# Gated linear attention and a low-rank feed-forward layer on eight cores: other numbers and places of zero products in the front

### What does this kernel compute?

```python
# x: (4, 1024, 256); _layernorm over the last axis
def gla(x, Wq, Wk, Wv, Wg, gk_w1, gk_w2, gk_b2, g_norm_w, Wo):    # 4 heads, dk 64, dv 128
    q, k, v = x @ Wq, x @ Wk, x @ Wv
    gk = log_sigmoid(x @ gk_w1 @ gk_w2 + gk_b2) / 16.0
    # per chunk, with b = cumsum(gk), state H:
    #   qg = q * exp(b) * scale;  kg = k * exp(-b)
    #   o = qg @ H + (qg @ kg.T * causal) @ v
    #   H = exp(b_last).T * H + (k * exp(b_last - b)).T @ v
    o_n = o / sqrt(mean(o * o) + EPS) * g_norm_w
    g = x @ Wg
    return (o_n * g * sigmoid(g)) @ Wo

x = x + gla(_layernorm(x), ...)
x = x + gelu(_layernorm(x) @ U1 @ V1 + b1) @ U2 @ V2 + b2
```

### What does the change do?

The zeros ahead of the spread product go from 7 to 9. Those ahead of the first transposition go from 3 to 1 + 2 + 2, with a wait for the first prefix tile's moments (`mv_done`) and one for the first inverse deviations (`rstd_done`) between them. Behind the first transposition there are 4 instead of 3. In the second half, 4 stand behind the transposition and 3 behind the first projection, where there were none.

```diff
             pe.wait_ge(zeros_done, 1)
-            warm_up(7)
+            warm_up(9)
             pe.wait_ge(consts, 2)
             spread_w2()
-            warm_up(3)
+            warm_up(1)
+            pe.wait_ge(mv_done[PRE], 1)
+            warm_up(2)
+            pe.wait_ge(rstd_done[PRE], 1)
+            warm_up(2)
             transpose_tokens(PRE, 0)
-            warm_up(3)
+            warm_up(4)
 
             project_T_high("wk", PRE, KPRE_BANK, 0)
             gate_low(PRE, 0)
             project_T_rest("wk", PRE, KPRE_BANK, 0)
             transpose_tokens(PRE, 1)
+            warm_up(4)
             project_T_high("wk", PRE, KPRE_BANK, 1)
+            warm_up(3)
             gate_low(PRE, 1)
             project_T_rest("wk", PRE, KPRE_BANK, 1)
             transpose_tokens(OWN, 0)
```

### What did one profiled run look like?

One profiled execution on the slowest core, in us unless ns is written; L12 is line 12 of the kernel. 1 busy time (PEld: TensorE's weight loads), 2 busy tenths in 40 slices (PEclk: granted clock), 3 DMA queues, 4 the chain that ended last, 5 costly groups with the idle time before them and its releaser, 6 DMA issues.

```text
span 75.0 us, 1443 instructions; the slowest of 8 cores (74.4 to 75.0 us)
## 1 busy us (share of the span) xinstructions
PE 69.2 (92%) x530; PEld 57.8 (77%) x530; DVE 45.9 (61%) x116; ACT 39.5 (53%) x97; POOL 32.2 (43%) x55
## 2 busy tenths in 40 slices
PE   4999995799999999999999999999997998999940
PEld 4959993778989888998998999889985593585520
DVE  1843899859950799793298700789977454030460
ACT  0715303796669659985500319985284129749100
POOL 5640594460079904965920004991069319000000
PEclk9999999999999999999999999999999999999999
DMA  0849998993000000000000000000000000000123
GB/s 3 205 116 203 332 347 275 361 348 110 9 0 0 0 4 0 0 0 9 9 0 0 0 0 9 0 0 0 0 0 0 0 0 0 9 0 0 44 99 137
DMA packets 3063, 4.93 MB, mean 66 GB/s; under 512 B 480, under 2 KB 1904, under 8 KB 3056
## 3 DMA queue, kind: packets, MB, share of 16 engines
q1 hardware_dynamic: 2880, 4.79, 20.6%
q10 hardware_dynamic: 176, 0.05, 0.4%
HBM read 4.31 MB, written 0.52 MB: 64 GB/s over the span
## 4 chain that ended last, share of the span: by engine, by line
PE 68%; DVE 11%; DMA 7%; POOL 3%; ACT 2%; issue 2%; SPq 2%
PE bank L744 10%; DMA x_pre<-x_pre_dram 7%; PE bank L909 5%; PE bank L692 5%; PE bank L832 5%; PE bank L918 5%; PE bank L694 5%; PE bank L693 5%; PE bank L790 4%; PE bank L926 3%; PE bank L845 3%; PE bank L808 3%; PE bank L722 2%; PE bank L777 2%; PE bank L875 2%
## 5 line engine op out<-in xcount | busy, mean ns | idle before, releaser
L931 PE MATMUL bank<-zeros 128*128 128x128 f32 x26 | 6.5, 433 | 1.1 <-POOL zeros L261 1.1
L620 DVE SCALAR_TENSOR_TENSOR gate<-bank,rrms,gate 128x128 f32<-128x128 f32 x16 | 4.5, 343 | 4.5 <-POOL rrms L324 4.4
L931 PEld LDWEIGHTS bank<-zeros 128*128 128x128 f32 x26 | 5.8, 330 | 1.7 <-POOL zeros L261 1.1
L369 ACT ACTIVATE gate<-bank 128x512 f32<-128x512 f32 x4 | 2.4, 597 | 6.3 <-PE bank L694 6.3
L378 ACT ACTIVATE hidden<-bank 128x128 f32<-128x128 f32 x16 | 4.2, 288 | 2.3 <-PE bank L845 2.3
L396 ACT ACTIVATE soft<-bank,pack 128x256 f32<-128x256 f32 x8 | 3.2, 477 | 2.9 <-PE bank L909 2.9
L280 POOL TENSOR_TENSOR wv_lo<-wv,wv_hi 128x1024 fp32r<-128x1024 f32 x1 | 2.8, 2773 | 4.5 <-ACT wv_hi L401 4.5
L909 PEld LDWEIGHTS bank<-pT,v 64*128 64x128 f32 x64 | 3.7, 188 | 0.7 <-DVE pT L642 0.4
L875 PE MATMUL bank<-wo,wg 128*128 128x256 f32 x16 | 4.3, 389 | 0.0
L322 POOL TENSOR_TENSOR meansq<-ssq,eps_sum 128x4 f32<-128x4 f32 x4 | 0.8, 202 | 7.9 <-ACT hidden L378 7.9
L324 POOL TENSOR_TENSOR rrms<-meansq,neg_half 128x4 f32<-128x4 f32 x4 | 4.0, 1010 | 0.3
(11 more groups left out here) (173 smaller groups left out, 203.8 us busy)
## 6 DMA issues: line engine op xcount, KB each, us to landing
x_pre<-x_pre_dram SPq DMA_DIRECT2D x4, 128.0 KB, 4.0
x_own<-x_own_dram SPq DMA_DIRECT2D x2, 256.0 KB, 6.2
wv<-wv_dram SPq DMA_DIRECT2D x1, 512.0 KB, 8.5
wg<-wg_dram SPq DMA_DIRECT2D x1, 512.0 KB, 9.2
wo<-wo_dram SPq DMA_DIRECT2D x1, 512.0 KB, 10.0
v<-v_dram SPq DMA_DIRECT2D x1, 512.0 KB, 10.0
out<-x_pre SPq DMA_DIRECT2D x4, 128.0 KB, 1.9
wk<-wk_dram SPq DMA_DIRECT2D x1, 256.0 KB, 4.3
```

Of the source, the lines that this page charges most:

```text
L620: yj = dve.scalar_tensor_tensor(out=y[:, j, e], in0=banks[SCORE_BANK[pair][hh]][:, i * dv:(i + 1) * dv], scalar=rrms[:, j, 2 * m + hh:2 * ...
L931: mm(banks[WARM_BANK][:, 0:P], zeros[:, :], zeros[:, :], start=True, stop=True)
```

### How fast was the old version?

| | before |
| --- | --- |
| time, median of 2 runs | 77.56 us (76.81 to 78.31) |
| profiled execution, own time | 76.75 us |
| its span (slowest core, core 6) | 75.0 us |
| spans of cores 0 to 7 | 74.9, 74.9, 74.9, 74.4, 74.9, 74.7, 75.0, 75.0 us |
| PE, PEld busy | 92%, 77% |
| DVE, ACT, POOL busy | 61%, 53%, 43% |
| granted TensorE clock, core 6 / core 7 / core 5 | 1.000 / 1.000 / 0.995 |
| chain that ended last | PE 68%, DVE 11%, DMA 7%, POOL 3% |

### Faster or slower?

Run time went up by 1.0%.

The changed kernel takes 77.95 us (median of 11 runs, 77.63 to 78.41), the kernel before 78.48 us (median of 10). The ratio is 1.0105, 95% interval 1.0065 to 1.0144, so the change makes the kernel about 0.8 us slower (1.05% of some 77 us), though its median over all executions is 0.53 us lower. Three later series gave 1.002 (0.998 to 1.006), 1.016 (1.006 to 1.026) and 1.006 (1.002 to 1.011).

What follows compares the result with a forecast made beforehand. The prefix tiles were taken as the bound: 5.31 us of waits for their load, then VectorE. Terms summed to -0.3 to +0.5 us, partly absorbed later, giving 76.8 us from the profiled 76.75 us, range 75.9 to 78.2 us.

Steps and rivals of the forecast that it cites:

- No visible difference: Whole kernel: likeliest outcome, 76.8 us after a profiled 76.75 us; chance of staying within 2% 0.78.
- The sum: Prefix stage: added zeros' delay against products given back by an earlier quick pace, -0.3 to +0.5 us, partly absorbed later.
- waits around the spread product: Slow cores, ahead of the first transposition: waits there take about 0.9 us of the eight added records' 1.9 us.
- The 0.53 us of wait for the normalized tile: Ahead of the first transposition: at the quick pace, this wait meets the zeros added there.
- the load would hide the delay: Slow cores, first half: VectorE runs later, but third and fourth tiles still wait for their load; 0.3 to 0.6 us delay.
- the quick pace come sooner: Cores quick only near 10 us: fewer pauses may give back 1.0 us of products, little of it on the chain.
- The seven products of the second half: Behind second-half transpositions: zeros of 0.9 and 0.65 us go into waits of 0.78 and 0.47 us; nothing to 0.2 us lost.
- The strongest way to the other side: Cores slow until 10 us: the transposition's whole delay and doubled zeros reach the end, 1.8 us later, about 78.6 us.
- A slowdown of over 2%: Whole kernel: the outcome of running slower by more than 2%, chance 0.10.

### Why was the prediction wrong?

**The outcome and its cause.** No visible difference was forecast, 76.8 us with 75.9 to 78.2 us; 77.95 us was measured, which lies in that range only because it was wide, and the kernel is 1.05% slower than the kernel before. Of the 1.15 us between forecast and time a part lies in the base: 76.75 us was a single execution, and the executions of the kernel before that the later ratios use have middle values of 77.06 to 77.47 us. The cause is the zero products ahead of the first transposition on cores whose TensorE is still at half pace when it comes to them. With the four products that stand behind the two waits taken out again, the ratio to the kernel before was 0.999 (0.994 to 1.005) where the whole change beside it had 1.006 (1.002 to 1.011), 0.62 us less. With four more instead, the time rose by 0.9 us to 78.90 us, ratio 1.026. With only the products ahead of the first transposition added, slow cores already ended at 75.7 to 76.1 us, where those of the kernel before ended at 74.7 to 75.0 us.

**The step that failed: how much of the added zeros would fill waits.** The sum took eight records as 1.9 us at the slow pace and gave 0.9 us of it back to waits around the spread product, so that the first transposition would begin near 8.0 us instead of 6.94 us. There was nothing to give back. On a slow core of the changed kernel it began at 8.64 us, 1.70 us later. The spread product began at 5.20 us instead of 4.35 us, 0.85 us for the two products ahead of it, and took as long as before, 1.15 us to the next record (5.50 less 4.35 us, 6.35 less 5.20 us). The zeros behind it took 2.29 us instead of 1.44 us, another 0.85 us. What had been taken for waits around the spread product were 0.23 and 0.65 us of idle time in the rows of the weight loads (PEld), while the matrix products ran on. Core 6 of the kernel before:

```profile
4.35 0.50 PEld L713 LDWEIGHTS bank<-w,spread 16*128 16x128 f32 x2 [0.23 <-issue]
5.50 1.35 PEld L931 LDWEIGHTS bank<-zeros 128*128 128x128 f32 x6 [0.65 <-issue]
```

```profile
4.35 1.22 PE L713 MATMUL bank<-w,spread 16*128 16x256 f32 x2
...
11.02 0.71 PE L706 MATMUL bank<-ident,xn_pre 128*128 128x128 f32 x4
...
14.71 1.03 PE L706 MATMUL bank<-ident,xn_own 128*128 128x128 f32 x8
```

From 1.06 us to the transposition such a core had no idle time to fill. The 0.53 us of wait for the normalized tile belonged to the quick cores; cores at half pace had none.

**The second step that failed: that the load would hide the delay.** The prediction expected only 0.3 to 0.6 us of delay there, because the third and fourth tiles wait for their load and VectorE anyway. Slow cores of the changed kernel came to the second transposition at 12.22 us, where the three slow cores of the kernel before came at 10.5 to 11.0 us, and to their own tiles at 15.76 to 15.91 us instead of 14.25 to 14.71 us. The chain of waits on such a core had nothing from 1.06 to 20 us but TensorE's own list, with 46% to 48% in the zeros; the load had dropped out of it. The end moved from 74.7 to 75.0 us to 75.9 to 76.2 us. The later stages gave back hardly anything: between own tiles' transposition and end lay 60.1 us (75.9 less 15.8) as against 60.3 us (75.0 less 14.7). Nor did the quick pace come sooner on such cores, which the prediction had set against the delay: the slow pace still reached past 8.93 us before (four records of the projection in 0.80 to 1.20 us instead of 0.71 us) and past 9.49 us after (eight of zeros in 1.16 to 1.61 us instead of 1.06 us).

**Why cores differ, and why one profile misled.** In the profiled execution all eight cores were quick before the first transposition, and it took 77.09 us, 0.3 us over the profiled execution of before. In four profiled executions of the changed kernel 8 of 32 cores were slow, and all eight ended at 75.9 us or later; of the 24 quick ones one did, whose fourth tile came late. The time is that of the slowest of eight cores, so one slow core is enough to set it. In one series 37 of 80 spans were at 75.7 us or more, against 5 of 88 for the kernel before. On the change of pace the Trainium skill, "TensorE: Matmul & The Clock Gate", section "What's actually happening", says that the array is throttled by default and activity releases it, and that the monitor doesn't start anew with a kernel. The traces agree as far as they go: every core began at the slow pace and became quick while it worked, and with the same list of work some were quick by 4.8 us (spread product in 0.69 us) and others only near 10 us. The Trainium skill puts the spread of that moment at 500 ns to either side; here it was some 5 us from the first core to the last, and the measurement decides.

**What was right.** The seven products of the second half were taken to fit into waits of 0.78 and 0.47 us. On cores that have both waits they do: from the last transposition of the half to the projection it is 1.22 us before and after, from there to the gate product 1.18 us before and after, and with only the products behind the first transposition changed the kernel took 77.60 and 77.26 us, ratios 1.001 (0.995 to 1.006) and 0.995 (0.991 to 1.000). On slow cores they are not free: with only the products ahead changed, four of the five slow cores had no wait for VectorE behind the second half's projection and came to their own tiles at 15.35 to 15.37 us, most slow cores of the whole change at 15.77 us; they ended at 75.7 to 76.0 us as against 75.9 to 76.2 us. The one product added behind the first transposition moved the projection from 8.93 to about 9.36 us on most slow cores of the kernel with only the products behind changed. Neither had a price in the time that was shown. The strongest way to the other side that was named, slow cores that keep the doubled zeros to the end, is what happened, at about half of the 1.8 us put on it: 0.9 to 1.0 us on such a core. A slowdown of over 2% was given a chance of 0.10, and this path had no share in the likeliest case, though three of eight cores in the trace of before were at the slow pace.

**What stays open.** With only the products ahead of the transposition changed, the ratio was 1.004 (0.998 to 1.010), which holds both no loss and the full one. A series of four executions with the zeros cut did not show the gain that the one of twelve did; in its trace a late fourth tile held the slowest core at 76.0 us. How much of the time such loads set on their own was not measured. Nor was it separated whether the added zeros keep the clock up later: a mean granted clock of 0.95 to 0.985 stands on 66 of 480 core records of the kernel before in the three later series and on 1 of 208 of the changed kernel.

### What carries over to other kernels?

Zero products that keep TensorE busy are paid at its pace of that moment: price them at the slow pace, on the slowest core, and put them only where that core waits. Read idle time from the row of the matrix products, not from that of the weight loads. In a program on several cores read all cores of more than one execution, since a span that a quarter to a half of the cores show sets the time in nearly all of them.

### What did the runs show of the hardware?

The clock line of the profile does not show the slow pace at the start. On a slow core of the changed kernel it stands at 1.00 in all of 1 to 10 us, while ten records of zeros take 2.50 us, and 1.38 us on a quick core beside it, which is near the ratio of the two levels, 1.2 and 2.4 GHz. It does show a later fall. One core of the kernel with only the products behind changed was quick at 5.73 us (six records in 0.94 us), then waited 0.99 us, and was slow again (eight records in 1.92 us). Its timeline of PE, and busy time by stretch (the seventh figure, behind POOL's, is the granted clock):

```profile
5.13 0.67 PE L713 MATMUL bank<-w,spread 16*128 16x256 f32 x2 [0.83 <-issue]
5.73 0.94 PE L931 MATMUL bank<-zeros 128*128 128x128 f32 x6
7.66 1.11 PE L706 MATMUL bank<-ident,xn_pre 128*128 128x128 f32 x4 [0.99 <-DVE xn_pre L498]
8.56 1.92 PE L931 MATMUL bank<-zeros 128*128 128x128 f32 x8
```

```profile
5.00:7.00 2.00, 1.53 (x8) 1.04 (x8) 0.97 (x5) 1.30 (x4) 0.76 (x2) 1.00 0.70 105
7.00:9.00 2.00, 1.34 (x7) 1.31 (x8) 1.27 (x5) 0.19 (x1) 0.15 (x1) 0.62 0.70 192
9.00:11.00 2.00, 2.00 (x11) 2.00 (x11) 1.53 (x6) 0.41 (x1) 1.69 (x5) 0.53 1.04 384
```

It ended at 76.1 us. The pace that the zeros had bought was lost again, and the clock fell to about half, 0.53 and 0.62 as means of the stretches. With only the products ahead changed another core, quick at 4.76 us, fell later, behind waits of 1.04, 0.61, 0.78 and 0.47 us between 8.5 and 14.2 us:

```profile
15.00:17.00 2.00, 2.00 (x12) 2.00 (x11) 1.03 (x3) 1.39 (x4) 1.21 (x1) 0.50 0.94 351
```

Pauses stood ahead of both falls, but a pause of that length alone does not bring one: with one product of zeros left between the spread product and the transposition, a quick core waited 1.08 us and its next eight records took 1.06 us. What brings the fall was not isolated. The profile page of a kernel whose clock line is full can still hold cores at half pace; only the lengths of equal records tell.
